# Cross-attention and expert layers of a transformer ahead of six local layers: one program, tile by tile

### Which function is being tuned?

```python
x = x + tanh(g_xattn[0]) * wide_cross_attention(layernorm(x), ctx, mask)    # 8 heads of 128, 77 keys, boolean mask
x = x + tanh(g_ffn[0])   * mixture(layernorm(x))        # shared silu(x@sw1)*(x@sw3)@sw2; 8 experts, gelu, top 2
x = x + tanh(g_xattn[1]) * narrow_cross_attention(layernorm(x), ctx)         # 16 heads of 8, 77 keys
x = x + tanh(g_ffn[1])   * local_transformer(layernorm(x))                   # 6 layers, 16 heads of 64, window 32

# cross attention: softmax(where(mask, -1e9, q @ k.T * scale)) @ v, heads joined, @ W_out
# mixture: s = sigmoid(x @ router_w.T); top 2 of s + bias; gates = s_sel / sum(s_sel)
#          sum over the experts of comb[n, e] * (gelu(x @ ew1[e]) @ ew2[e])
# local layer: x += attention(shift(x)) @ Wo; x += ffn(layernorm(shift(x)))
```

### Which lines change?

The stages ahead of the local layers become one program with no meeting of the engines between them: every dependence is a semaphore. Layer norm, its root (one power on GpSimd in the place of the ten VectorE instructions) and the transpose of the rows run for one tile at a time and are woven into the stage ahead. GpSimd widens the wide mask to bf16, and TensorE adds it into the scores. The probabilities are turned and multiplied in pieces of 128 columns over the bounds of heads: 5 in the place of 8 for the wide attention, 10 in the place of 16 for the narrow one; the output weights are laid out to fit. The shared gate uses Tanh, from the same table as Gelu, and half the gate. The buffers of the front and of the local stage share one arena. ScalarE issues the loads of the context, x, the mask and the gates; SyncE issues all others at once, without waiting for a stage. The local layers keep their instructions; their waits for the front are semaphores.

```diff
+W_CHUNKS = [(c, min(P, W_ROWS - P * c)) for c in range(-(-W_ROWS // P))]
+N_CHUNKS = [(c, min(P, N_ROWS - P * c)) for c in range(-(-N_ROWS // P))]
+NORM_PARTS = [(0, 7), (7, 14), (14, 16)]
...
+def front_loads(sp, w, f):
+    sp.dma_start(f.ident[:], w["ident"]).then_inc(f.load["ident"], 16)
+    sp.dma_start(f.wk[:], w["L0_xattn_W_K"]).then_inc(f.load["wk"], 16)
+    sp.dma_start(f.wq[:], w["L0_xattn_W_Q"]).then_inc(f.load["wq"], 16)
+    sp.dma_start(f.wv[:], w["L0_xattn_W_V"]).then_inc(f.load["wv"], 16)
+    sp.dma_start(f.wfc[:], w["L0_xattn_W_fc"].rearrange("(h p) n -> p h n", p=P)).then_inc(f.load["wfc"], 16)
...
+def front_tensor(pe, f, bank):
...
+    def turn_rows(k, t):
+        pe.wait_ge(f.rows_done, TILES * k + t + 1)
+        pe.wait_ge(f.xnT_copied, 1 + TILES * (k - 1) + t)
+        pe.transpose(LNB[k][:, P * t:P * t + P], f.xn[:, t, :], ident[:]).then_inc(f.turned, 1)
+    def scores1(i):
+        if i == 0:
+            pe.wait_ge(f.xnT_copied, 1)
+        pe.wait_ge(f.mask_ready1, i + 1)
         for c in range(2):
+            if i == 0:
+                pe.wait_ge(f.m_copied1, c + 1)
+            if i == 2:
+                pe.wait_ge(f.shifted1, c + 1)
+            sc = SC1[i][c][:, 0:W_G]
+            pe.matmul(sc, f.ident16[:], f.mask16[:, i, W_G * c:W_G * c + W_G], start=True, stop=False,
+                      skip_group_check=True)
+            pe.matmul(sc, f.xnT[:, i, :], f.to_scores[:, 4 * c:4 * c + 4, :].rearrange("p h t -> p (h t)"),
+                      start=False, stop=True, skip_group_check=True).then_inc(f.score_out1, 1)
+    def transpose_probs1(j):
+        if j == 0:
+            pe.wait_ge(f.small_copied3, 3)
+        need(pe, f.prob_copied1, 2 * j)
+        for c, rows in W_CHUNKS:
+            if c == 0 or c == 2:
+                pe.wait_ge(f.probs_done1, 2 * j + 1 + c // 2)
+            ins = pe.transpose(TR1[c // 4][0:rows, P * (c % 4):P * (c % 4) + P], f.probs[:, j, P * c:P * c + rows],
+                               ident[:])
+            if c >= 3:
+                ins.then_inc(f.prob_T1, 1)
+    def output1(j):
+        need(pe, f.x_done1, j)
+        for c, rows in W_CHUNKS:
+            if c == 0 or c == 4:
+                pe.wait_ge(f.prob_copied1, 2 * j + 1 + c // 4)
+            ins = pe.matmul(OUT1[:, D * j:D * j + D], f.pT[0:rows, j % 2, c, :], f.to_out[0:rows, c, :],
+                            start=(c == 0), stop=(c == len(W_CHUNKS) - 1))
+        ins.then_inc(f.y_out1, 1)
...
+    def route():
+        pe.wait_ge(f.load["w2"], 16 * 8)
+        pe.wait_ge(f.xnT_copied, 1 + TILES)
+        pe.wait_ge(f.prob_copied1, 2 * TILES)
+        for t in range(TILES):
+            ins = pe.matmul(ROUTER[:, E * t:E * t + E], f.xnT[:, t, :], f.w2["router"][:], start=True, stop=True)
+        ins.then_inc(f.route_out2, 1)
...
+    def scores3(i, c):
...
+    def transpose_probs3(j):
+        for g in range(3):
+            n = 3 * j + g
+            pe.wait_ge(f.probs_done3, n + 1)
+            if n == 0:
+                pe.wait_ge(f.x_done2, TILES)
+            need(pe, f.prob_copied3, n - 1)
+            for c, rows in N_CHUNKS[4 * g:4 * g + 4]:
+                ins = pe.transpose(TR3[n % 2][0:rows, P * (c % 4):P * (c % 4) + P],
+                                   f.probs3[:, j, P * c:P * c + rows], ident[:])
+            ins.then_inc(f.prob_T3, 1)
...
+    pe.wait_ge(f.ident16_done, 1)
+    scores1(0)
+    scores1(1)
...
+    small_products()
+    scores1(2)
+    values_out()
+    transpose_probs1(0)
+    pe.wait_ge(f.o_copied1, 2)
+    output1(0)
+    transpose_probs1(1)
+    output1(1)
+    transpose_probs1(2)
+    turn_rows(1, 0)
+    output1(2)
+    turn_rows(1, 1)
+    to_scores3(0)
+    to_scores3(1)
+    turn_rows(1, 2)
+    to_scores3(2)
+    route()
+    shared_in(0)
+    shared_in(1)
+    expert(0)
+    shared_up(0)
+    shared_up(1)
+    for e in range(1, E):
+        expert(e)
+    expert_outputs(0)
+    shared_outputs()
+    expert_outputs(1)
+    expert_outputs(2)
+    turn_rows(2, 0)
+    to_out3(0)
+    to_out3(1)
+    for c in range(3):
+        scores3(0, c)
+    to_out3(2)
+    turn_rows(2, 1)
+    scores3(1, 0)
+    turn_rows(2, 2)
+    scores3(1, 1)
+    scores3(1, 2)
+    for c in range(3):
+        scores3(2, c)
+    for j in range(TILES):
+        transpose_probs3(j)
+        output3(j)
...
+def front_scalar(act, w, f, lw, band16, band_ready, bank):
...
+    act.dma_start(f.ctx_rows[:], w["ctx"]).then_inc(f.load["ctx"], 16)
+    act.dma_start(f.x_all[:], w["x"].rearrange("(t p) d -> p t d", p=P)).then_inc(f.load["x"], 16)
+    act.dma_start(f.mask[:], w["mask"]).then_inc(f.load["mask"], 16)
+    act.dma_start(f.gates[:, 0:2], w["g_xattn"].partition_broadcast(P)).then_inc(f.load["gates"], 16)
+    act.dma_start(f.gates[:, 2:4], w["g_ffn"].partition_broadcast(P)).then_inc(f.load["gates"], 16)
...
+    act.preload_act_table_set("sigmoid_and_others")
...
+    act.preload_act_table_set("gelu_and_others")
+    for c in range(HS):
+        act.wait_ge(f.shared_in2, c + 1)
+        act.activation(f.gT[:, c, :], SHARED_IN[c][:, 0:WINDOW], ACT.Tanh, scale=0.5).then_inc(f.tanh_done2, 1)
+    for e in range(E):
+        act.wait_ge(f.expert_out2, e + 1)
+        act.activation(f.hT[:, e, :], EXPERT[e % 4][:, 0:WINDOW], ACT.Gelu).then_inc(f.gelu_done2, 1)
+    act.preload_act_table_set("exp_and_others")
+    act.wait_ge(lw.small_loaded, 16 * N_SMALL)
+    act.copy(band16[:], lw.band[:]).then_inc(band_ready, 1)
...
+def front_vector(dve, f, lw, bank):
...
+    def ln_stats(k, t):
+        base = LN_FIRST + 3 * (TILES * (k - 1) + t)
+        dve.bn_stats(f.stats[:, t, :], x_all[:, t, :]).then_inc(f.ln_step, 1)
+        dve.wait_ge(f.ln_step, base + 1)
+        dve.bn_aggr(mv[:, t, :], f.stats[:, t, :]).then_inc(f.ln_step, 1)
+        dve.wait_ge(f.ln_step, base + 2)
+        dve.tensor_scalar(f.var[:, t:t + 1], mv[:, t, 1:2], 1e-5, None, ALU.add).then_inc(f.ln_step, 1)
+    def ln_rows(k, t):
+        dve.wait_ge(f.ln_root, 2 + TILES * (k - 1) + t)
+        if k == 3:
+            if t == 0:
+                dve.wait_ge(lw.small_loaded, 16 * N_SMALL)
+            dve.tensor_tensor(rstd[:, t:t + 1], rstd[:, t:t + 1], lw.valid[:, t:t + 1], ALU.mult).then_inc(f.validated, 1)
+            dve.wait_ge(f.validated, t + 1)
+        dve.tensor_scalar(xn[:, t, :], x_all[:, t, :], mv[:, t, 0:1], rstd[:, t:t + 1], ALU.subtract, ALU.mult)\
+            .then_inc(f.rows_done, 1)
+    def softmax_front1(i):
         for c in range(2):
+            dve.wait_ge(f.score_out1, 2 * i + c + 1)
+            dve.tensor_reduce(f.stat[:, i, 0, 4 * c:4 * c + 4], rows(SC1[i][c][:, 0:W_G]), AX, ALU.max)\
+                .then_inc(f.max_done1, 1)
         for c in range(2):
+            dve.wait_ge(f.max_done1, 2 * i + c + 1)
+            m = f.stat[:, i, 0, 4 * c:4 * c + 4].unsqueeze(2).broadcast_to([P, 4, CTX])
+            dve.tensor_tensor(rows(f.probs[:, i, W_G * c:W_G * c + W_G]), rows(SC1[i][c][:, 0:W_G]), m, ALU.subtract)\
+                .then_inc(f.shifted1, 1)
...
+    def open_gate(c):
+        dve.wait_ge(f.tanh_done2, c + 1)
+        dve.scalar_tensor_tensor(f.sT[:, c, :], f.gT[:, c, :], 1.0, SHARED_IN[c][:, 0:WINDOW], ALU.add, ALU.mult)\
+            .then_inc(f.opened2, 1)
+    def gate_rows(c):
+        dve.wait_ge(f.shared_up2, c + 1)
+        dve.wait_ge(f.opened2, c + 1)
+        dve.tensor_tensor(f.sT[:, c, :], f.sT[:, c, :], SHARED_UP[c][:, 0:WINDOW], ALU.mult).then_inc(f.gated2, 1)
...
+    softmax_front1(0)
+    softmax_front1(1)
+    softmax_back1(0)
+    softmax_front1(2)
+    softmax_back1(1)
+    softmax_back1(2)
+    dve.wait_ge(f.gates_done, 2)
+    add1(0)
+    ln_stats(1, 0)
+    add1(1)
+    ln_rows(1, 0)
+    ln_stats(1, 1)
+    add1(2)
+    ln_rows(1, 1)
+    ln_stats(1, 2)
+    ln_rows(1, 2)
+    choose_experts()
+    open_gate(0)
+    open_gate(1)
+    gate_rows(0)
+    gate_rows(1)
+    combine(0)
+    ln_stats(2, 0)
+    combine(1)
+    ln_rows(2, 0)
+    ln_stats(2, 1)
+    combine(2)
+    ln_rows(2, 1)
+    ln_stats(2, 2)
+    row_max3(0)
+    ln_rows(2, 2)
+    subtract_max3(0)
+    row_max3(1)
+    subtract_max3(1)
+    invert3(0)
+    row_max3(2)
+    subtract_max3(2)
+    invert3(1)
+    invert3(2)
+    add3(0)
+    ln_stats(3, 0)
+    add3(1)
+    ln_rows(3, 0)
+    ln_stats(3, 1)
+    add3(2)
+    ln_rows(3, 1)
+    ln_stats(3, 2)
+    ln_rows(3, 2)
+def front_gpsimd(pool, f, lb):
+    def root(k, t):
+        pool.wait_ge(f.ln_step, LN_FIRST + 3 * (TILES * (k - 1) + t) + 3)
+        pool.tensor_tensor(f.rstd[:, t:t + 1], f.var[:, t:t + 1], f.minus_half[:, t:t + 1], ALU.pow).then_inc(f.ln_root, 1)
+    def widen_mask(i):
+        pool.tensor_scalar(f.mask16[:, i, :], f.mask[:, i, :], -1e30, None, ALU.mult).then_inc(f.mask_ready1, 1)
...
+    pool.memset(f.minus_half[:], -0.5).then_inc(f.constants, 1)
+    pool.memset(f.strips[:], 0.0).then_inc(f.constants, 1)
+    pool.wait_ge(f.constants, 1)
+    pool.wait_ge(f.ln_step, LN_FIRST)
```

(111 more changed lines are left out.)

1056 lines of the change are left out of this document (479 added, 577 removed).

### Where does the old version spend its time?

How to read it: one execution, slowest core, us unless ns; L and a number is a source line. 1 busy time by engine, 2 the same in 40 slices (tenths; PEclk the granted TensorE clock), 3 DMA queues, 4 the chain that set the end, 5 groups by cost and what they waited for, 6 DMA issues and landing times.

```text
span 471.9 us, 9606 instructions; the slowest of 8 cores (463.5 to 471.9 us)
## 1 busy us (share of the span) xinstructions
PE 359.2 (76%) x3608; PEld 256.1 (54%) x3608; DVE 309.6 (66%) x838; ACT 235.2 (50%) x437; POOL 188.6 (40%) x215
## 2 busy tenths in 40 slices
PE   0886894994669788786788898888788878878584
PEld 0865473583235547562455675656465646545473
DVE  0484755654557787727597769795977697959602
ACT  1232542251244557544467467666574757665522
POOL 0032200244253645514364635554446454646300
PEclk9997798798668989787899699998897989998956
DMA  5266299100020104100101041106010421020100
GB/s 153 71 159 155 96 282 263 43 1 1 1 67 1 45 3 116 66 24 6 46 1 46 3 134 78 46 2 205 26 46 3 147 85 46 2 69 1 44 3 9
DMA packets 19482, 30.63 MB, mean 65 GB/s; under 512 B 6624, under 2 KB 13931, under 8 KB 18667
## 3 DMA queue, kind: packets, MB, share of 16 engines
q1 hardware_dynamic: 19435, 30.01, 21.7%
HBM read 22.04 MB, written 0.10 MB: 47 GB/s over the span
## 4 chain that ended last, share of the span: by engine, by line
issue 23%; POOL 21%; PE 17%; DVE 12%; ACT 1%; POOLq 0%; DVEq 0%; ACTq 0%
POOL heads L1554 10%; POOL probs L1568 5%; POOL heads L1562 4%; PE bank L1085 4%; PE bank L1153 2%; PE bank L1045 2%; PE bank L1066 2%; PE bank L1168 2%; PE bank L1160 2%; POOL lnr L1585 2%; PE bank L1118 2%; DVE row_top L1420 1%; DVE turned L1369 1%; DVE probs L1426 1%; DVE rowsum L1430 1%
## 5 line engine op out<-in xcount | busy, mean ns | idle before, releaser
L1554 POOL TENSOR_TENSOR heads<-kept,turned 128x512 f32<-128x512 f32 x54 | 68.1, 1269 | 17.6 <-DVE turned L1369 17.6
L1045 PE MATMUL bank<-wqkv,xs 128*128 128x512 f32 x108 | 67.5, 736 | 4.2 <-DVE turned L1369 2.4
L1562 POOL TENSOR_TENSOR heads<-heads,factor 128x512 f32<-128x512 f32 x41 | 48.7, 1203 | 53.1 <-DVE factor L1405 53.1
L1568 POOL TENSOR_TENSOR probs<-probs,rowinv 128x512 f32<-128x512 f32 x22 | 22.6, 1042 | 83.8 <-DVE rowinv L1433 83.8
L1363 DVE TENSOR_TENSOR kept<-bank,cos_l 128x512 f32<-128x512 f32 x54 | 37.0, 686 | 13.3 <-ACT squares L1261 13.0
L1261 ACT ACTIVATE squares<-bank 128x512 f32<-128x512 f32 x54 | 31.1, 597 | 21.2 <-PE bank L1045 20.9
L1066 PE MATMUL bank<-ident,heads 128*128 128x128 f32 x216 | 33.5, 294 | 5.6 <-POOL heads L1562 5.4
L1094 PE MATMUL bank<-ident,probs 128*128 128x128 f32 x88 | 16.9, 324 | 27.1 <-POOL probs L1568 27.1
L1066 PEld LDWEIGHTS bank<-ident,heads 128*128 128x128 f32 x216 | 28.1, 157 | 16.3 <-POOL heads L1562 11.3
L1369 DVE TENSOR_TENSOR turned<-bank,sin_l 128x512 f32<-128x512 f32 x54 | 36.8, 682 | 0.0
L1377 DVE TENSOR_REDUCE factor<-squares 128x8 f32<-128x512 f32 x54 | 36.3, 676 | 0.0
(11 more groups left out here) (193 smaller groups left out, 782.4 us busy)
## 6 DMA issues: line engine op xcount, KB each, us to landing
wqkv<-in_L_ffn_Wqkv SPq DMA_DIRECT2D x6, 1536.0 KB, 7.8
v_win<-v_raw SPq DMA_DIRECT2D x21, 256.0 KB, 3.2
v_win<-v_raw SPq DMA_DIRECT2D x18, 128.0 KB, 3.1
w<-in_L_ffn_W SPq DMA_DIRECT2D x6, 341.0 KB, 8.2
w_ew<-in_L_ffn_ew SPq DMA_DIRECT2D x2, 512.0 KB, 4.8
w<-in_L_ffn_W SPq DMA_DIRECT2D x2, 384.0 KB
s_wk<-in_L_xattn_W_K SPq DMA_DIRECT2D x1, 512.0 KB, 9.6
s_wq<-in_L_xattn_W_Q SPq DMA_DIRECT2D x1, 512.0 KB, 10.4
```

Of the source, the lines that this page charges most:

```text
L1045: pe.matmul(QK[p % 2][:], xs[:, 0:P], wqkv[:, layer % 2, first:first + 512], start=True, stop=True).then_inc(qk_out, 1)
L1554: pool.tensor_tensor(heads[:, p, :], kept[:, p, :], turned[:, p, :], ALU.add).then_inc(joined, 1)
L1562: pool.tensor_tensor(h, h, r, ALU.mult).then_inc(normed, 1)
L1568: pool.tensor_tensor(p, p, r, ALU.mult).then_inc(probs_done, 1)
```

### How fast was the old version?

| | before |
|---|---|
| median of 3 runs | 478.24 us (477.9 to 481.14) |
| profiled execution, its own time | 473.66 us |
| profiled execution, span of the slowest core | 471.9 us (the cores 463.5 to 471.9) |
| PE, DVE, ACT, POOL busy | 76%, 66%, 50%, 40% of the span |
| first instruction of the local layers on PE | 118.25 us after the span's start |
| mean granted TensorE clock, by core | 0.861 to 0.893 of full speed |

### What was predicted before the run?

A serial chain of stages, no engine near full, was taken to bound the first 118.25 us; seven gains summing to 33 us should end it near 85. From 478.24, it predicted 445 us, 8 in 10 between 436 and 456.

### What happened to the run time?

Faster: a run takes 5.7% less time than it did.

| | before | changed |
|---|---|---|
| median, 6 runs each side by side | 479.69 us (476.35 to 482.84) | 452.67 us (450.18 to 453.81) |
| ratio | | 0.9432, 95% interval 0.9369 to 0.9494 |
| profiled execution, span of the slowest core | 471.9 us | 448.4 us |
| first instruction of the local layers on TensorE, mean of the 8 cores (range) | 115.6 us (109.8 to 119.8) | 89.5 us (86.8 to 91.8) |
| from there to the end, mean of the 8 cores | 352.1 us | 353.7 us |

The account below looks back on a forecast made before the run.

Parts of the forecast that it names:

- wide attention, mixture and narrow attention: Three stages ahead of the local layers, each forecast to give 5 us, block ends of the first two included.
- the seams it had 14: Stretches between parts: 5 us at norm and router, 5 at the norm behind the mixture, 4 behind the narrow attention.
- the wide attention, norm and router: From 24.52 to 55.01 us: 5 us for the wide attention, 5 for the norm and router behind it.
- the mixture and its norm: From 55.01 to 84.71 us: 5 us for the mixture, 5 of 7.2 for the norm and first scores behind it.
- the narrow attention and its norm: From 84.71 to 118.25 us: 5 us for the narrow attention, 4 of 7.1 for the norm behind it.
- the load phase: Up to the first masked copy at 24.52 us: earlier weight issue and missing block ends should give 4 us.
- the wide attention, 5 us forecast: From 24.52 to 44.33 us: masked copies leaving VectorE (2.9), the block end (2.08) and fewer tail pieces, taken as 5.
- The mixture, 5 us forecast: From 55.01 to 77.48 us: the block end (3.29) and a table switch go, 5 us.
- The narrow attention, 5 us forecast: From 84.71 to 111.20 us: fewer pieces shorten the 6.18 us wait at the end and stalls between, 5 us.
- the prediction's way to a slower kernel: Local layers 10% (35 us) longer through lower clock or late weights: about 480 us; slower by over 1% given 0.02.

### Why was the prediction right in its sum and off in its split?

The prediction was a sum of seven gains ahead of the local layers, 33 us, and said that nothing changes behind them. The time came out at 452.67 us where 445 had been forecast: 27.0 us gained, inside the stated range of 436 to 456 us.

**Main cause.** The 26.1 us gained ahead of the local layers split so, by runs that put parts back one at a time. With the tiles unwoven, so that each norm again waits for the last tile, 8.9 us were lost. With the engines also meeting again at the ends of eight stages, and the loads and GpSimd's preparations again where the stages had put them, 14.7 us more were lost (12.6 by the time). What was then left of the change was worth 2.5 us, too little for the time to resolve. So the end of the meetings, with what they hold back, is the main cause, by 14.7 of 26.1 us; row tile by row tile is second. When GpSimd's head spreading and zeros were moved out of the way and the meetings kept, 7.9 of the 14.7 us came back, 6.4 of them where that work had stood: nearly half of the price was preparation that a meeting kept from running early. The split holds for this order of putting back. The pieces of 128 columns alone, put back by head in the changed kernel, cost 6.4 us of the front.

**The sum held in part because errors in its split offset.** From the start of its softmax to its last add the wide attention took 18.0 us in place of 19.0, the narrow one 25.0 in place of 26.9, the mixture 19.3 in place of 18.3: the parts themselves gave 1.9 us. The three seams between them (norm, turned rows, router) took 6.8 us in place of 30.0. The prediction's premise was right, a serial chain ahead of the local layers that bounds the gain, but it asked too much of the parts and too little of the seams. That the one error makes up for half of the other is luck, and the total still came out a fifth short, 26.1 us ahead of the local layers where 33 were forecast. Of the 15 us that it had set for wide attention, mixture and narrow attention, 5.4 were ends of blocks (2.08 and 3.29), which belong to the seams; of the other 9.6 came 1.9. For the seams it had 14, with those ends 19.4, and 23.2 came. Taken together, a part with the seam behind it, the terms were close: 10 forecast and 7.7 measured for the wide attention, norm and router; 10 and 8.9 for the mixture and its norm; 9 and 8.5 for the narrow attention and its norm.

**The step that was mis-sized: the load phase, 4 us forecast, 1.0 measured.** The forecast took the wait of 5.11 us for the first weight from one core and assumed that an earlier weight moves all that follows. That core had the longest such wait of the eight; on five of them it is 1.7 to 3.0 us. The weight did come earlier, the first product at 6.9 us in place of 9.7 in the mean. But x had been issued ahead of the large weights before, and now was issued on ScalarE's queue beside them, and its first statistics came at 9.8 us in place of 8.5. On the slowest core it landed at 10.0 us, TensorE stood still from 10.1 to 13.55 for the normed rows, and its matmuls, which had run at about half rate from the first one on, stayed there up to about 22 us (1.23 us for two of 308 columns, later 0.68). With x issued first the first wide softmax came 2.9 us earlier and the local layers 2.5 us earlier.

**The same in the wide attention, 5 us forecast, 1.0 measured without its block end.** Six masked copies of 0.48 us did leave VectorE, but TensorE was then the one to wait for: from 13.55 to 30.6 us it has no gap, with the mask's matmuls and the narrow attention's small products now among its own. The forecast had put the mask's matmuls into TensorE's idle time; they stand on the path, with about 1.2 us from their starts to those of the next matmuls. With x first, and so at full rate, the wide attention took 17.4 us in place of 18.0; the half rate is the smaller part of it. No run took the mask or the small products off TensorE, so the rest is read from the trace and not tested.

**The mixture, 5 us forecast, 1.0 lost.** Of the 5 us, 3.29 were the block's end, which belongs to the seam, and the rest a table switch. From the router to the first combination it did become 0.95 us shorter (9.4 in place of 10.3). But the combination of the three tiles took 9.9 us in place of 8.05: the woven norms stand between the tiles on VectorE, which is busy for 9.5 of those 9.9 us. With the tiles unwoven it took 8.7. The forecast had given weaving no price.

**The narrow attention, 5 us forecast, 1.9 measured.** Fewer pieces did shorten the path there. With pieces by head put back it took 31.2 us in place of 25.0. With the fewer pieces but the engines meeting and the norms not woven in it took 23.8, where the kernel before took 26.9. But the changed kernel writes its zeros on GpSimd from 65.9 to 69.9 us, just as VectorE norms the last tile; that norm took 3.31 us in place of 0.35, TensorE waited 2.59 us for it, and VectorE then 1.95 us for the scores. With the zeros written by VectorE later on, the norm took 0.34 us and the stretch from the first maximum to the first add was 1.7 us shorter; the start of the local layers did not move, since the zeros then stood ahead of the last add. That kernel took 0.9282 of the time before in place of 0.9432, and why it did is open.

**The second norm's seam** gave 6.7 us, and could have given more. Two of the woven norms there were held in the same way, for 1.18 and 2.28 us in place of 0.35 on all eight cores, while GpSimd spread the heads. In the kernel before, the same work had held two instructions of the root's chain, so this wait was moved and not removed.

**What the prediction's way to a slower kernel was worth.** It feared a lower granted clock or late weights in the local layers. Neither came: the cores' mean granted clock is 0.871 to 0.907, where it was 0.861 to 0.893, and the local layers took 353.7 us in the mean in place of 352.1, within the 350.2 to 353.7 us that they took over all kernels that were run.

### What carries over to other kernels?

A stage boundary is priced by three waits, not by the meeting's own fraction of a microsecond (0.32 us where all are ready): the work of the next stage that could have run under this one's last tiles, the preparations of an idle engine that start only after it and then stand ahead of the critical work, and the slowest queue, which may be the load queue that no busy share shows. When such a boundary is taken away, look at what was ordered by it unnoticed: here a small load that had been ahead of the large ones, and GpSimd's zeros and head spreading that now fell on norms. Give weaving a price on the engine that carries both stages: 1.2 us in the mixture here. Read a wait on all cores before it goes into a sum. Sum a forecast by seams first: here they gave 23.2 of 26.1 us, and the parts themselves next to nothing.

### What did the runs show of the hardware?

A write of zeros on GpSimd holds up a VectorE instruction that goes from SBUF to SBUF. In the changed kernel a norm of 128 x 128 fp32 took 2.31 to 3.31 us on all cores while four such writes ran, and 0.33 to 0.34 us on all cores without them; three maxima from PSUM, which ran from 65.22 to 66.78 us beside the first writes, kept their time (1.56 us). The timelines of GpSimd and VectorE in the unwoven kernel without meetings, core 3, show that the norm ends in the midst of the writes, about when one of them does:

```profile
69.34 0.20 POOL L1731 MEMSET xs<- 128x129 uint32 x1
69.48 1.16 POOL L1731 MEMSET kT<- 128x1280 uint32 x1
70.58 1.80 POOL L1731 MEMSET qT<- 128x2048 uint32 x1
72.33 1.02 POOL L1731 MEMSET aT<- 128x1024 uint32 x1
```

```profile
69.42 3.04 DVE L673 TENSOR_SCALAR xn_all<-x_all,ln_mv,ln_rstd 128x128 f32<-128x128 f32 x1 [0.18 <-POOL ln_rstd L869]
```

Work on GpSimd that is not a write of zeros does it too, and did so before the change. Beside its head spreading two small instructions of the root's chain, on 128 x 3 values, took 2.18 us each in place of 0.16 to 0.17, the first on all eight cores and the second on six. Each ends with the instruction that it stands beside; core 3 of the kernel before:

```profile
45.35 2.26 POOL L626 TENSOR_TENSOR s_k_own<-s_kT,w_own 128x1232 f32<-128x1232 f32 x1 [7.46 <-ACT s_kT L654]
45.47 2.18 DVE L124 TENSOR_SCALAR ln_rstd<-ln_var 128x3 int32<-128x3 int32 x1
47.58 2.26 POOL L626 TENSOR_TENSOR s_v_own<-s_vT,w_own 128x1232 f32<-128x1232 f32 x1
47.67 2.18 DVE L126 TENSOR_TENSOR ln_tmp<-ln_rstd 128x3 f32<-128x3 f32 x1
```

The Trainium skill says in "SBUF — State Buffer", section "SBUF: two separate sides", that VectorE and GpSimd share one pair of ports as an exclusive lock, taken by a GpSimd instruction, by a VectorE one in a mode that uses two ports, or by a VectorE one with two inputs in SBUF where the GpSimd instruction reads SBUF, and that the loser is blocked outright. By that rule a norm started beside a write waits for it; the traces agree, and add that it can lose to the next write too, since 3.04 us is longer than any single one (1.80).

TensorE's first matmuls took about twice the time of later ones of the same shape, though the granted clock of those stretches reads 1.00. Sixteen matmuls for the first weight took 3.67 us in the changed kernel (6.41) and with x early (7.76). Later in the changed kernel sixteen of the same shape took half of that:

```profile
23.59 1.91 PE L465 MATMUL bank<-ctxT,s_wv 128*128 128x77 f32 x16
```

By these durations the first ones ran at the lower of the clock's two levels, 1.2 in place of 2.4 GHz. With x early the engine had no gap behind them, and from 13.69 us sixteen such matmuls took 2.11 us. In the changed kernel it stood still for 3.47 us up to 13.55, and its matmuls stayed slow until about 22.3 (1.23 us against 0.68 for two of 308 columns). Over the cores, the first wide scores took 1.23 us on six of eight, and 0.68 on all eight with x early. The idle time alone does not settle it: on cores 4 and 5 they took 0.68 after 2.99 and 2.79 us of it, and on core 2 they took 1.23 after 1.62. The Trainium skill, "TensorE: Matmul & The Clock Gate", section "Part 1: The HAM clock gate", says that the low rate is the default and that activity releases it, and the two traces agree: both start slow and become fast later.

SyncE's load issues can stand for long: the three issues of one weight took 18.49 us in the kernel before, with the transfers of the ones ahead under way. Such a queue costs nothing until an engine must meet it.
